# GpSimd's passes cut to 128 columns, the norm products moved by a point, the context split by halves, late loads reordered

### What is the reference?

```python
def rms_norm(x, scale, eps=1e-6):            # over all 2048 columns, before the heads are split
    return x * rsqrt(mean(square(x), -1, keepdims=True) + eps) * scale
q = rms_norm(x @ q_w + q_b, nq_s).reshape(B, S, 16, 128)
k = rms_norm(ctx @ ki_w + ki_b, nki_s).reshape(B, 64, 16, 128)
v = (ctx @ vi_w + vi_b).reshape(B, 64, 16, 128)
a = softmax(einsum('bshd,blhd->bhsl', q, k) / sqrt(128)) @ v
...
x = x + tanh(g_xattn[0]) * (a @ o_w + o_b)          # x stands for layernorm(x) ahead of q
x = x + tanh(g_ffn[0]) * mixture(layernorm(x))      # 8 experts of rank 16, top 2
x = x + tanh(g_xattn[1]) * gated_context(layernorm(x), ctx)
x = x + tanh(g_ffn[1]) * experts(layernorm(x))      # 8 experts of rank 64, top 1
```

### What does the change do?

GpSimd's passes over 512 or 256 columns become passes over 128. `norms` moves from point "d" to point "e" of the body's first head, `mean_squares` from (0, "e") to (1, "a"); `score_factors` is cut in two, `score_guess` with one Newton step at (1, "b") and the other two steps behind the probability copy of head 1. The context is split by token halves, the first half a head earlier; context and tokens get semaphores of their own. In the opening, loads of value weights, output weights, the residual and the next context are issued among the stores of the weights. The statistics of group 1's tokens move from heads 1 and 2 of body -1 to head 5, and the output bias is added at a body's end.

```diff
--- before.py
+++ after.py
@@ -104,8 +104,8 @@
 IDENT_READY = 2
 FIRST_HEADS = 4
 FIRST_K = 4
-WEIGHT_ORDER = [(n, p) for p in range(2) for n in ("k", "q")] + [(n, p) for p in range(2, PAIRS) for n in "kq"]
-WEIGHT_ORDER[1], WEIGHT_ORDER[2] = WEIGHT_ORDER[2], WEIGHT_ORDER[1]
+WEIGHT_ORDER = [("k", 0), ("k", 1), ("q", 0), ("q", 1)] + [(n, p) for p in range(2, PAIRS) for n in "kq"]
+PIECE = P
 PARTS = (slice(0, FIRST_HEADS * HD), slice(FIRST_HEADS * HD, INNER))
 TURN_LAG, ATT_LAG, OUT_LAG = 2, 3, 3
 POINTS = "abcde"
...
@@ -642,23 +644,28 @@
         load_weights("k", 1)
         load_weights("q", 1)
         keep_weights(0)
+        load_inputs(1)
         keep_weights(1)
-        load_inputs(1)
-        load_value_weights(0)
-        load_value_weights(1)
         sp.dma_start(tg[:, 0:2], g_xattn.partition_broadcast(P)).then_inc(s_gate, 16)
         sp.dma_start(tg[:, 2:4], g_ffn.partition_broadcast(P)).then_inc(s_gate, 16)
         sp.dma_start(obias[:, :], o_b.partition_broadcast(P)).then_inc(s_bias, 16)
         sp.dma_start(bias0[:, :], b0.partition_broadcast(P)).then_inc(s_bias, 16)
         sp.dma_start(gbias[:, :], gate_b.partition_broadcast(P)).then_inc(s_bias, 16)
-        load_residual(0)
-        sp.dma_start(oraw[:, :, :], o_w.rearrange("(h p) d -> p h d", h=H)).then_inc(s_oraw, 16)
-        load_turned(1)
         for h in range(1, H, 2):
             if h + 3 < H:
                 keep_weights((h + 3) // 2)
             else:
                 fetch_weights(0, h)
+            if h == 1:
+                load_value_weights(0)
+            if h == 3:
+                load_turned(1)
+            if h == 5:
+                load_value_weights(1)
+            if h == 9:
+                sp.dma_start(oraw[:, :, :], o_w.rearrange("(h p) d -> p h d", h=H)).then_inc(s_oraw, 16)
+            if h == 11:
+                load_residual(0)
             if h == 13:
                 load_inputs(2)
         keep_values(0)
@@ -697,28 +704,36 @@
             pool.memset(prefer[:, :, e:e + 1], float(E0 - e)).then_inc(s_ones, 1)
         pool.memset(pt[:, :, :], 0.0).then_inc(s_ptzero, 1)
 
+        def in_pieces(out, a, b, op):
+            for at in range(0, GT, PIECE):
+                piece = slice(at, at + PIECE)
+                last = pool.tensor_tensor(out[:, piece], a[:, piece], b[:, piece], op)
+            return last
+
         def add_squares(g, h):
             total = k_sum[:, g % 2, :], q_sum[:, g % 2, :]
             pool.wait_ge(k_read.sem, k_read.count(g, h))
             if h == 1:
                 k_added.wait(pool, g - 1, H - 2)
-            pool.tensor_tensor(k_sq[:, h % 2, :] if h else total[0], k_sb[:, h % 4, :], k_sb[:, h % 4, :],
-                               ALU.mult).then_inc(k_squared.sem, 1)
+            in_pieces(k_sq[:, h % 2, :] if h else total[0], k_sb[:, h % 4, :], k_sb[:, h % 4, :],
+                      ALU.mult).then_inc(k_squared.sem, 1)
             if h:
                 pool.wait_ge(k_squared.sem, k_squared.count(g, h))
                 if h > 1:
                     pool.wait_ge(k_added.sem, k_added.count(g, h - 2))
-                pool.tensor_tensor(total[0], total[0], k_sq[:, h % 2, :], ALU.add).then_inc(k_added.sem, 1)
+                in_pieces(total[0], total[0], k_sq[:, h % 2, :], ALU.add).then_inc(k_added.sem, 1)
             if h and g:
                 pool.wait_ge(q_squared.sem, q_squared.count(g, h))
                 if h > 1:
                     pool.wait_ge(q_added.sem, q_added.count(g, h - 2))
-                pool.tensor_tensor(total[1], total[1], q_sq[:, h % 2, :], ALU.add).then_inc(q_added.sem, 1)
+                in_pieces(total[1], total[1], q_sq[:, h % 2, :], ALU.add).then_inc(q_added.sem, 1)
 
         def with_output_bias(b):
             pool.wait_ge(xres_in.sem, xres_in.count(b, 15))
             for t in range(NT):
-                last = pool.tensor_tensor(xres[:, t, :], xres[:, t, :], obias[:, :], ALU.add)
+                for c in range(DC):
+                    part = slice(c * P, (c + 1) * P)
+                    last = pool.tensor_tensor(xres[:, t, part], xres[:, t, part], obias[:, part], ALU.add)
             last.then_inc(xres_ready.sem, 1)
 
         def with_mixture_bias(s):
@@ -726,7 +741,9 @@
             if s == LAST:
                 pool.wait_ge(xn_half[0], 1)
...
@@ -745,10 +763,10 @@
                     with_mixture_bias(b - 1)
                 if b >= 1 and h == 11:
                     with_context_sum(b - 1)
-                if b >= 0 and h == 14:
-                    with_output_bias(b)
                 if b + 1 < NG:
                     add_squares(b + 1, h)
+            if b >= 0:
+                with_output_bias(b)
 
         body(-1)
         pool.wait_ge(s_obias, 1)
@@ -799,22 +817,23 @@
         def first_context():
             act.wait_ge(cs_in.sem, cs_in.count(0, 15))
             for c in range(DC):
-                act.activation(context[0][0][:, c, :], cs[:, c, :], ACT.Copy).then_inc(split_hi.sem, 1)
+                act.activation(context[0][0][:, c, :], cs[:, c, :], ACT.Copy).then_inc(context_hi.sem, 1)
 
         def first_tokens(j):
             act.wait_ge(tr_full.sem, tr_full.count(0, j))
             act.activation(feature_major(xt_hi, j), token_major(bank_of("tr", j, 0)), ACT.Copy).then_inc(tr_read.sem, 1)
 
-        def split_context(g):
+        def split_context(g, half):
             act.wait_ge(cs_in.sem, cs_in.count(g, 15))
             if g >= 2:
-                act.wait_ge(v_full.sem, v_full.count(g - 2, H - 1))
-            act.activation(context[g % 2][0][:, :, :], cs[:, :, :], ACT.Copy).then_inc(split_hi.sem, 1)
+                act.wait_ge(v_full.sem, v_full.count(g - 2, H - 2 + half))
+            act.activation(feature_major(context[g % 2][0], half), feature_major(cs, half),
+                           ACT.Copy).then_inc(context_hi.sem, 1)
 
         def split_tokens(g):
             act.wait_ge(tr_read.sem, tr_read.count(g, 1))
             q_full.wait(act, g - 1, H - 1)
-            act.activation(xt_hi[:, :, :], xs[:, :, :], ACT.Copy).then_inc(split_hi.sem, 1)
+            act.activation(xt_hi[:, :, :], xs[:, :, :], ACT.Copy).then_inc(tokens_hi.sem, 1)
 
         def attn_hi(g, h):
             act.wait_ge(pv_full.sem, pv_full.count(g, h))
@@ -980,7 +999,7 @@
             if live(b, h):
                 project_v(b, h)
             if final:
-                split_context(b + 2)
+                split_context(b + 2, 1)
             share(b, h, "c")
             if main and h % 2 == 1:
                 project_q(b + 1, h)
@@ -992,6 +1011,8 @@
                 split_tokens(b + 2)
             share(b, h, "d")
             share(b, h, "e")
+            if h == H - 2 and b + 2 < NG:
+                split_context(b + 2, 0)
 
         def end():
             later_normalise(LAST, 0, xres, xn1_ready, (2, 3))
@@ -1145,7 +1166,8 @@
             b, p = bank_for(n, g, h), h // 2
             hi, lo = context[g % 2] if n == "k" else (xt_hi, xt_lo)
             if h == 0:
-                pe.wait_ge(split_lo.sem, split_lo.count(g, "kq".index(n)))
+                ready = context_lo if n == "k" else tokens_lo
+                pe.wait_ge(ready.sem, ready.count(g, 1 if n == "k" else 0))
             if g == 0:
                 pe.wait_ge(s_wlo, WEIGHT_ORDER.index((n, p)) + 1)
             else:
@@ -1267,7 +1289,7 @@
         def transposes(g, j):
             if j == 0:
                 pe.wait_ge(xn_ready.sem, xn_ready.count(g, 0))
-                split_lo.wait(pe, g - 1, 1)
+                tokens_lo.wait(pe, g - 1, 0)
             turned(g, "tr", j, xin, tr_full)
 
         def choice_share(b, h, p):
@@ -1325,7 +1347,7 @@
             if "N" in parts:
                 if at in TURN_AT:
                     transposes(b + 2, TURN_AT[at])
-            if "F" in parts and at == (0, "d"):
+            if "F" in parts and at == (0, "e"):
                 norms(b)
 
         def step(b, h):
@@ -1531,10 +1553,13 @@
             dve.tensor_scalar(squares[:, NT * SEQ:NT * SEQ + NT], bank_of("rq", 0, g)[:, 0:NT],
                               1.0 / INNER, RMS_EPS, ALU.mult, ALU.add).then_inc(rk_read.sem, 1)
 
-        def score_factors(g):
+        def score_guess(g):
             dve.wait_ge(rk_read.sem, rk_read.count(g, 0))
             rsqrt_guess(dve, chain, rqk[:, :], nqk_t[:, :], squares[:, :])
-            rsqrt_newton(dve, chain, rqk[:, :], nqk_t[:, :], squares[:, :], 3)
+            rsqrt_newton(dve, chain, rqk[:, :], nqk_t[:, :], squares[:, :], 1)
+
+        def score_factors(g):
+            rsqrt_newton(dve, chain, rqk[:, :], nqk_t[:, :], squares[:, :], 2)
             for t in range(NT):
                 last = dve.tensor_scalar(rr[:, g % 2, t, :], rqk[:, t * SEQ:(t + 1) * SEQ],
                                          rqk[:, NT * SEQ + t:NT * SEQ + t + 1], -float(HD) ** -0.5, ALU.mult, ALU.mult)
@@ -1547,16 +1572,17 @@
                             at_ps[:, :]).then_inc(scores_read.sem, 1)
 
```

(61 more changed lines are left out.)

### What does the profiler show before the change?

How to read it: one execution, slowest core, us unless ns; L and a number is a source line. 1 busy time by engine, 2 the same in 40 slices (tenths; PEclk the granted TensorE clock), 3 DMA queues, 4 the chain that set the end, 5 groups by cost and what they waited for, 6 DMA issues and landing times.

```text
span 1392.2 us, 26516 instructions
## 1 busy us (share of the span) xinstructions
PE 1281.2 (92%) x9929; PEld 1120.3 (80%) x9929; DVE 861.7 (62%) x2180; ACT 806.6 (58%) x2177; POOL 496.9 (36%) x465
## 2 busy tenths in 40 slices
PE   7898998999898998989989899898989999788898
PEld 6677897888788987888779888798878998787686
DVE  4446548774575646766466655757566564677575
ACT  5556776656644666456655566546764566555622
POOL 2444452534334343344423344234433445100000
PEclk9899999999999999999999999999999999889999
DMA  8543364423432333323442343332433242212201
GB/s 290 218 167 137 142 221 152 137 92 122 152 121 92 122 128 130 122 90 125 146 141 91 121 137 119 125 122 91 137 137 121 77 137 92 91 61 79 89 1 46
DMA packets 51692, 171.37 MB, mean 123 GB/s; under 512 B 4592, under 2 KB 23280, under 8 KB 43248
## 3 DMA queue, kind: packets, MB, share of 16 engines
q1 hardware_dynamic: 51568, 169.69, 35.3%
HBM read 148.70 MB, written 20.97 MB: 122 GB/s over the span
## 4 chain that ended last, share of the span: by engine, by line
PE 79%; DVE 10%; ACT 5%; issue 4%; SPq 1%; DMA 1%; POOL 0%; POOLq 0%; ACTq 0%; DVEq 0%
PE bank L118 56%; PE bank L1089 8%; PE bank L1100 4%; PE bank L1210 2%; PE bank L1222 2%; PE bank L1078 2%; ACT logit L827 1%; DVE rstd L82 1%; ACT xn L863 1%; PE bank L1254 1%; PE bank L1164 1%; PE bank L1362 1%; DVE ntmp L81 1%; DVE ao_lo L1583 1%; PE bank L1061 1%
## 5 line engine op out<-in xcount | busy, mean ns | idle before, releaser
L705 POOL TENSOR_TENSOR k_sq<-k_sb 128x512 f32<-128x512 f32 x120 | 126.5, 1054 | 356.2 <-ACT k_sb L840 356.2
L716 POOL TENSOR_TENSOR q_sum<-q_sum,q_sq 128x512 f32<-128x512 f32 x105 | 137.5, 1309 | 279.3 <-ACT q_sq L857 278.7
L118 PE MATMUL bank<-ct_hi,wqk 128*128 128x512 f32 x512 | 193.5, 420 | 14.7 <-issue 10.3
L118 PE MATMUL bank<-so,ao_hi 128*128 128x256 f32 x1008 | 200.8, 297 | 1.5 <-DVE ao_lo L1583 1.5
L118 PE MATMUL bank<-sv,ct_hi 128*128 128x256 f32 x1024 | 198.4, 292 | 0.0
L118 PE MATMUL bank<-xt_hi,wqk 128*128 128x512 f32 x512 | 185.9, 405 | 10.4 <-ACT k_sb L840 9.6
L827 ACT ACTIVATE logit<-logit,least 128x64 f32<-128x64 f32 x512 | 171.1, 341 | 41.8 <-DVE least L1595 41.8
L1583 DVE SCALAR_TENSOR_TENSOR ao_lo<-bank,vecs,ao_hi 128x512 fp32r<-128x512 f32 x126 | 94.5, 750 | 142.4 <-ACT ao_hi L821 141.9
L1089 PEld LDWEIGHTS bank<-pt,v_sb 128*128 128x128 f32 x1024 | 134.6, 195 | 44.1 <-issue 36.3
L118 PEld LDWEIGHTS bank<-sv,ct_hi 128*128 128x128 f32 x1024 | 161.6, 192 | 10.0 <-issue 7.3
L118 PEld LDWEIGHTS bank<-so,ao_hi 128*128 128x128 f32 x1008 | 159.4, 195 | 10.0 <-issue 9.9
(11 more groups left out here) (218 smaller groups left out, 2743.6 us busy)
## 6 DMA issues: line engine op xcount, KB each, us to landing
wqk<-qk_scratch SPq DMA_DIRECT2D x56, 1024.0 KB, 6.1
sv<-v_scratch SPq DMA_DIRECT2D x56, 512.0 KB, 3.3
so<-o_scratch SPq DMA_DIRECT2D x56, 512.0 KB, 3.3
qk_scratch<-wqk SPq DMA_DIRECT2D x8, 1024.0 KB, 4.0
xin<-in_x_dram SPq DMA_DIRECT2D x8, 512.0 KB, 6.7
cs<-in_ctx_turned_dram SPq DMA_DIRECT2D x8, 512.0 KB, 7.1
xres<-in_x_dram SPq DMA_DIRECT2D x8, 512.0 KB, 7.7
v_scratch<-sv SPq DMA_DIRECT2D x8, 512.0 KB, 2.6
```

The costliest lines, as they stand in the source:

```text
L118: last = pe.matmul(out, lhs[a], rhs[b], start=start and n == 0, stop=stop and n == 2, **kw)
L705: pool.tensor_tensor(k_sq[:, h % 2, :] if h else total[0], k_sb[:, h % 4, :], k_sb[:, h % 4, :], ALU.mult).then_inc(k_squared.sem, 1)
L716: pool.tensor_tensor(total[1], total[1], q_sq[:, h % 2, :], ALU.add).then_inc(q_added.sem, 1)
```

### How fast was the old version?

| | us |
|---|---|
| median of 3 runs (1387.26 to 1400.32) | 1389.5 |
| the profiled execution, its own time | 1393.94 |
| span of the profile | 1392.2 |
| TensorE busy | 1281.2 (92%) |
| VectorE busy | 861.7 (62%) |
| ScalarE busy | 806.6 (58%) |
| GpSimd busy | 496.9 (36%) |
| mean granted TensorE clock | 0.976 |

### What happened to the run time?

Faster: a run takes 3.3% less time than it did.

The kernel after takes 1345.17 us (median of 4 runs, 1343.74 to 1349.02) against 1389.23 for the kernel before. The ratio is 0.9671, with a 95% interval from 0.9617 to 0.9726: about 45.7 us less by the ratio, and 44.1 between the medians. The profiled execution has a span of 1346.9 us, 45.3 less than before.

The account below looks back on a forecast made before the run. The prediction took TensorE to bound the kernel, busy 1281 of 1392 us. It summed 1389.5 - 11 (norm product's wait) - 9 (opening) + 2 (pieces), halves of the context 0, to 1371.5 us, range 1357 to 1388.

Parts of the forecast that it names:

- pieces cut one long hold into several short ones, so a chain gains little or loses: VectorE's small operations beside GpSimd's passes: 128-column pieces were claimed not to shorten the hold; booked as a 2 us loss.
- The cost of a piece: GpSimd's passes: a fixed 0.24 us each, so 0.51 us a piece and 2.04 a pass at worst.
- The norm product's wait: At each group's start, for VectorE's split of transposed tokens: 14.8 us in six waits, 11 expected back through an output product.
- At most 111 us of its idle time can be won: Bound on the whole kernel: TensorE is busy 1281 of 1392 us, so only its idle time can be won.
- The opening: At the start, a weight pair's store waits behind load issues on SyncE; loads behind stores were expected to win 9 us.
- 10.9 us of waits: TensorE's waits of 5.7 and 5.2 us, put down to the late store; 9 us of them expected back.
- The 5.7 us of the scores: Scores wait 5.7 us for VectorE's copy, put down to the late store of a weight pair.
- The 5.2 us: A projection waits up to 5.2 us for a key eviction, put down to the same late store.
- The way to a slower kernel: Four fixed costs a pass hold VectorE's chains: some 112 heads lose 0.3 us each, 34 us, giving 1403 us; slower 0.11.

### Why was the prediction wrong?

The kernel became 45.7 us faster (ratio 0.9671), and the prediction said 18, with a range whose fast end was 11.8 us short. The main cause that it missed is GpSimd's passes in pieces of 128 columns: put alone into the kernel before, they made it 17.2 us faster, where a loss of 2 us was booked. That is 19.2 of the 26.3 us between forecast and measurement. Three parts made the gain: undone one at a time in the kernel after, GpSimd's pieces are worth 17.2 us, the later norm products with their chain in two parts 15.6, and the order of the opening's loads 10.8. That is 43.6 of 45.7 us, but each of the three is known only to some 9 us, so that they add up is likely and not shown. The halves of the context, the later statistics and the output bias at a body's end were not tried alone.

- **The step that failed: "pieces cut one long hold into several short ones, so a chain gains little or loses", booked as a loss of 2 us.** Put alone into the kernel before, the pieces won 17.2 us (ratio 0.9876, 0.984 to 0.9911). The cost of a piece was forecast well: 0.51 us, measured 0.49 to 0.52. GpSimd's busy time rose by 212 us and cost nothing that a run showed. The mistake was to add up the holds as if a chain had to sit through all of them. One chain shows it, ten small operations ahead of a split that TensorE waits for. It gets one operation through after each piece. With whole passes it lost 0.7 to 1.0 us to each of the three passes beside it and took 4.64 us; with pieces of 128 columns it lost some 0.2 us an operation, took 3.31 us, and was over before the pieces were. TensorE's wait behind that chain fell from 14.4 to 7.7 us over the kernel. With pieces of 256 columns, six of them beside ten operations, it still lost 0.3 to 0.5 us to each piece and took 4.52 us. The wait's 6.7 us are not the whole 17.2: the first key products of the token groups waited some 6 us less, and where the wait behind that chain, at 2.9 us, was followed by a lower granted clock in three of five groups, at 1.5 us it was so in none. What held the first key products was not followed up, so for them the cause stays argued. The Trainium skill states such a hold in "SBUF — State Buffer", section "SBUF: two separate sides": an operation of VectorE with two inputs in the state buffer and an operation of GpSimd that reads there take turns on a shared pair of ports, each for its whole instruction. The trace agrees: an operation of 0.16 us took 1.15 beside a pass of 1.26, and 0.32 to 0.38 beside pieces of 0.40 to 0.47.
- **The norm product's wait: right place, too small a price.** The forecast was 11 us back from 14.8 us of waits, by an output product in front of the norm product. The waits fell to 6.6 us, 8.2 us less, so the output product does not cover them all. Undoing this part cost 15.6 us all the same. The norm product's waits are 8.5 us of that, and clock is most of the rest: behind one of the waits of 2.52 us that came back the granted clock was 0.87 over 12.8 us, against 1.00 at the same place behind a wait of 1.10, and TensorE's busy time over the kernel rose by 5.7 us for the same products.
- **"At most 111 us of its idle time can be won" left the clock out.** The bound took TensorE's 1281 us of busy time as fixed. It fell by 9.6 us, as the mean granted clock rose from 0.976 to 0.987.
- **The opening: the store right, the waits misread, the number in part luck.** The prediction had the store of a weight pair wait behind the issue of the loads, and 9 us to be won of 10.9 us of waits. With the old order of the loads alone put back the kernel lost 10.8 us, and TensorE waited 12.2 us in one piece for an eviction by ScalarE, which stood before the buffer of that store. But the 10.9 us were added up from two waits that are not the store's. The 5.7 us of the scores came before that store was issued, behind 6.7 us in which VectorE stood idle for the tokens of the next group and their statistics; the change moves these statistics, and with the old loads put back this wait stayed away. The 5.2 us stand behind the opening, at 115 us, and 3.7 us of them are still there after the change. The store's own wait in the kernel before was 4.3 us, at 52 us.
- **The way to a slower kernel did not come.** It had the fixed costs of four pieces hold VectorE's chains for longer. VectorE's busy time fell by 26.6 us instead, to 835.1. GpSimd had the time for its pieces: it is busy for 53% of the span after the change, and TensorE's waits show none for it but one of 1.8 us at the start, which was there before.

### What carries over to other kernels?

Where VectorE runs chains of small linked operations next to GpSimd and TensorE waits behind them, count the cost of GpSimd's passes by the chain: each link can be held once, by no more than what is left of one instruction, so instructions as short as GpSimd has time for can pay even when their sum grows by 43%. Try more than one length: in the chain above pieces of 256 columns saved 0.12 us and those of 128 saved 1.33. Price a wait of TensorE with the clock in it: read the granted clock in the stretch behind the wait beside the wait itself. In an opening with one issuing queue, put the stores that free a buffer ahead of loads that nobody needs yet.

### What did the runs show of the hardware?

- One DMA issue on SyncE took 9.4 to 10.0 us in the opening where its neighbours took 0.3 to 3.1: the issue of the 512 KB context load behind some 5 MB of loads that had been issued in the 9 us before it. In the kernel after, with most of those loads later, the issue of the same load took 0.43 us. The queue that issues is itself a thing to wait for.
- A 128-column pass of GpSimd, f32 with two inputs, is recorded with 0.42 us (the square of one tile) to 0.52 us (a sum), against 1.05 and 1.30 for 512 columns: four times as many instructions made the passes 51 to 60% longer in sum (4 x 0.494 against 1.309, 4 x 0.417 against 1.054, 4 x 0.520 against 1.303).
- TensorE's granted clock often fell to its lower level right behind a single wait of 2.2 to 2.9 us, and seldom behind one of 1.1 to 1.5: at the product that sums the squares over the partitions (the norm product) behind five of six waits of 2.5 us (norm products put back) and one of six of 1.1 us (kernel after; two of six with the old loads put back); at the first product of the layer with the mixture behind three of five of 2.9 us (kernel before, and whole passes put back) and none of five of 1.5 us (kernel after).
